# Weights of the experts rounded and split behind the SiLU, one turn earlier

**Profiler page.** How to read it: one execution, slowest core, us unless ns; L and a number is a source line. 1 busy time by engine, 2 the same in 40 slices (tenths; PEclk the granted TensorE clock), 3 DMA queues, 4 the chain that set the end, 5 groups by cost and what they waited for, 6 DMA issues and landing times.

```text
span 2124.7 us, 32645 instructions
## 1 busy us (share of the span) xinstructions
PE 1963.5 (92%) x11134; PEld 1674.0 (79%) x11134; DVE 1314.9 (62%) x3471; ACT 1086.3 (51%) x1989; POOL 1101.2 (52%) x1251
## 2 busy tenths in 40 slices
PE   6996899599999999999999999999999974998987
PEld 4665888578888888888888888888888864898854
DVE  5996566455576576575575665665765643565477
ACT  6874666444445454455454454554544532565753
POOL 6876666453255545645645545555445236575500
PEclk9998999899999999999999999999999987899999
DMA  8434888791032031120220310110200202899878
GB/s 282 154 119 150 280 285 286 262 306 41 1 100 79 22 99 40 61 87 23 90 80 21 99 40 21 60 41 21 60 11 21 80 11 75 236 330 310 283 243 278
DMA packets 236407, 270.09 MB, mean 127 GB/s; under 512 B 25489, under 2 KB 186322, under 8 KB 236242
## 3 DMA queue, kind: packets, MB, share of 16 engines
q1 hardware_dynamic: 199122, 192.40, 28.4%
q0 software_dynamic: 28672, 67.22, 9.4%
q10 hardware_dynamic: 8448, 8.39, 1.1%
HBM read 150.35 MB, written 117.57 MB: 126 GB/s over the span
## 4 chain that ended last, share of the span: by engine, by line
PE 67%; DVE 6%; DMA 2%; issue 2%; ACT 2%; POOL 2%; SPq 0%; ACTq 0%; DVEq 0%; POOLq 0%
PE attention_ring L1944 23%; PE attention_acc L1974 15%; PE attention_acc L1964 8%; PE attention_acc L2164 2%; PE attention_work L2020 2%; DMA home_room<-slot_rows 2%; PE attention_work L2037 2%; PE attention_work L2053 2%; PE attention_work L2057 2%; PE attention_ring L2154 2%; PE attention_acc L2154 2%; PE attention_ring L2189 2%; DVE attention_hid_l L1673 1%; PE attention_ring L2141 1%; PE attention_work L1932 1%
## 5 line engine op out<-in xcount | busy, mean ns | idle before, releaser
L1673 DVE TENSOR_TENSOR attention_hid_l<-attention_gelu,attention_hid_h 128x512 fp32r<-128x512 f32 x384 | 287.3, 748 | 487.1 <-ACT attention_gelu L1316 326.9
L1313 ACT ACTIVATE attention_hid_h<-attention_ring,home_b 128x512 fp32r<-128x512 f32 x384 | 264.3, 688 | 536.4 <-PE attention_ring L1944 536.0
L1316 ACT ACTIVATE attention_gelu<-attention_ring,home_b 128x512 f32<-128x512 f32 x384 | 261.6, 681 | 0.0
L1944 PE MATMUL attention_ring<-attention_n_t_h,home_w_h 128*128 128x512 f32 x512 | 204.0, 398 | 1.6 <-DVE attention_n_t_l L1665 1.6
L1974 PE MATMUL attention_acc<-attention_hid_h,home_w_h 128*128 128x512 f32 x512 | 201.2, 393 | 2.9 <-DVE home_room L1690 1.3
L1944 PE MATMUL attention_ring<-attention_n_t_h,home_w_l 128*128 128x512 f32 x512 | 199.8, 390 | 0.0
L1944 PE MATMUL attention_ring<-attention_n_t_l,home_w_h 128*128 128x512 f32 x512 | 199.5, 390 | 0.0
L1974 PE MATMUL attention_acc<-attention_hid_l,home_w_h 128*128 128x512 f32 x512 | 199.5, 390 | 0.0
L1974 PE MATMUL attention_acc<-attention_hid_h,home_w_l 128*128 128x512 f32 x512 | 199.3, 389 | 0.0
L1155 POOL DMA_INDIRECT home_room<-expert_rows,routing_slots x128 | 136.4, 1066 | 93.4 <-issue 53.6
L1203 POOL DMA_INDIRECT slot_rows<-attention_xn,attention_slot_at x120 | 123.6, 1030 | 94.7 <-DVE attention_meta_at L1608 62.8
(11 more groups left out here) (284 smaller groups left out, 5245.2 us busy)
## 6 DMA issues: line engine op xcount, KB each, us to landing
experts_w<-in_L_ffn_w SPq DMA_DIRECT2D x64, 256.0 KB, 4.0
expert_rows<-experts_y SPq DMA_DIRECT2D x64, 256.0 KB, 3.8
slot_rows<-const_zeros SPq DMA_DIRECT2D x16, 1024.0 KB, 10.4
token_rows<-const_zeros SPq DMA_DIRECT2D x16, 1024.0 KB, 9.8
home_room<-in_L_ffn_w SPq DMA_DIRECT2D x64, 256.0 KB, 4.7
home_room<-slot_rows SPq DMA_DIRECT2D x64, 256.0 KB, 4.5
final_y_rows<-token_rows SPq DMA_DIRECT2D x32, 512.0 KB, 7.2
dispatch_x_in<-in_L_attn_x SPq DMA_DIRECT2D x16, 512.0 KB, 5.8
```

Of the source, the lines that this page charges most:

```text
L1313: act.activation(hid[n % PARTS][0][:, :], ring[n % RING][:, :], ACT.Gelu, bias=b1[:, m, c:c + 1])
L1316: act.activation(gelu[n % GELUS][:, :], ring[n % RING][:, :], ACT.Gelu, bias=b1[:, m, c:c + 1]).then_inc(ring_free, 1)
L1673: dve.tensor_tensor(hid[n % PARTS][1][:, :], gelu[n % GELUS][:, :], hid[n % PARTS][0][:, :].bitcast(fp32), ALU.subtract).then_inc(hid_read ...
L1944: last = pe.matmul(ring[n % RING][:, :], w1[m][wp][:, k, c * P:(c + 1) * P], rows_t[xp][:, k, :], start=(q == 0), stop=(q == 2 * len(TERMS ...
```

**Starting point.**

| | us |
|---|---|
| median of 3 runs | 2133.68 (2133.31 to 2135.13) |
| profiled execution | 2126.41 |
| its span | 2124.7 |
| TensorE busy | 1963.5 (92%) |
| VectorE busy | 1314.9 (62%) |
| ScalarE busy | 1086.3 (51%) |
| GpSimd busy | 1101.2 (52%) |

**Reference program.**

```python
H, I, E, K, CAP = 256, 128, 64, 2, 256
xb = buf[:, :CAP]                                # (E, CAP, H) rows gathered by expert
gu = jnp.einsum('ech,ehf->ecf', xb, w13)
g, u = jnp.split(gu, 2, axis=-1)
hact = jax.nn.silu(g) * u
yb = jnp.einsum('eci,eih->ech', hact, w2)
```

**Modification.** In both experts stages, the rounding of the weights of an expert by ScalarE and their split by VectorE move from behind the work on the same expert's rows to behind the SiLU and the product of the expert two in front, which is earlier by that. TensorE's program, the loads and the buffers are the same. The first stage:

```diff
             gate(0)
+            round_weights(2)
             for e in range(EXPERTS):
                 if e + 2 < EXPERTS:
                     round_rows(e + 2)
-                    round_weights(e + 2)
                 if e:
                     copy_y(e - 1)
                 if e + 1 < EXPERTS:
                     gate(e + 1)
+                if e + 3 < EXPERTS:
+                    round_weights(e + 3)
                 if home and e % 8 == 7 and e // 8 < 6:
                     home.round(act, e // 8)
...
             gated(0)
+            split_weights(2)
             for e in range(EXPERTS):
                 if e + 2 < EXPERTS:
                     split_rows(e + 2)
-                    split_weights(e + 2)
                 if e + 1 < EXPERTS:
                     gated(e + 1)
+                if e + 3 < EXPERTS:
+                    split_weights(e + 3)
                 if home and e % 8 == 7 and e // 8 < 6:
                     home.subtract(dve, e // 8)
```

**After the run.** Change in run time: +0.68%.

The change makes the kernel slower: 2148.12 us median (2140.04 to 2152.13, 10 runs) against 2132.3 us (2129.14 to 2135.13, 10 runs), a ratio of 1.0068 with a 95% interval of 1.0052 to 1.0084, so 15.8 us between the medians. The profiled executions lie outside these ranges, 2156.72 us after and 2126.41 us before, so differences read from the two traces are about twice that between the medians (their spans differ by 30.3 us); they serve to place the loss and to show its make-up, not its size.

The account below looks back on a forecast made before the run. The weights' arrival was taken as already a limit in the first experts stage. A loss of 12 us there and 0 us in the second stage stood behind the forecast of 2146 us, 2131 to 2164 us in 8 of 10 cases.

Parts of the forecast that it names:

- The loads don't start earlier, the data are only asked for sooner: First experts stage: weights' load still waits behind a store for the output copy; data asked for about 1.7 us sooner.
- A longer ring costs 12 us: First experts stage: chain over two experts grows from 6.06 to 6.66 us, at most 19 us in all, counted as 12.
- a discount: First experts stage: at most 19 us cut to 12, as half the experts had no wait and a slower stage helps.
- A slower stage eases the load: First experts stage: running slower eases the weights' load; one reason to count 12 us, not 19; no size of its own.
- The stall behind the six MLP roundings stays at 2.35 us: First experts stage: six extra roundings (1.92 us) start later behind late weights, using up VectorE's 0.69 us saving; TensorE's stall unchanged.
- The second stage gives 0 us: Second experts stage: weights, loaded further ahead, fit ScalarE's 0.89 us idle before the rows' rounding; nothing changes, 0 us.
- The strongest way to the other side: First experts stage: loads land sooner, split-weight stalls shorten by a split each, clock holds, 2126 us; faster had chance 0.16.

**Why the prediction was right in its time, and wrong in terms of its sum.**

The forecast was 2146 us, slower, and the kernel took 2148.12 against 2132.3 us. The main cause of the loss is that in the first experts stage ScalarE, which works through its program in order, now comes to most experts' weights before they have landed, and what stands behind them has to wait: the rounding of the next rows and, once in eight experts, the rounding of a large MLP weight (the MLP rounding). TensorE stalls when their results are late. ScalarE's wait for that transfer rose from 17.2 to 55.8 us. With nothing but the load moved one turn earlier, the changed order took 2118.19 us against 2116.34 for the old one, a difference within the spread of the runs, where it had been 15.8 us.

**The loads don't start earlier, the data are only asked for sooner: held.** The load still stands behind a store that waits for the copy of an output: it was issued 0.40 us behind the copy's end before the change and 0.39 us after, with the store between them. The Trainium skill's page "DMA: Bandwidth & Descriptors", section "Anatomy of one DMA — SWDGE (gpsimd) path", says that DMA engines don't wait on semaphores, and that a wait is taken by the issuing sequencer ahead of dispatch; the trace agrees. Moving the load ahead in that queue was worth 30 us to the changed kernel.

**A longer ring costs 12 us: right in kind, wrong in how it was summed.** The sum followed the chain from the copy of an output over the load's issue, its landing and the roundings to the copy two experts on, 6.06 us, put a 0.60 us rounding of rows into it, and charged 0.30 us to every expert, less a discount. The chain did lengthen: after the change, the copies of two turns lay 6.07, 6.31, 7.00 and 6.49 us apart in one stretch (start of copies from 302.12 to 317.69). But it sets the pace only once the lead of the loads is used up. Before the change, 6.06 us was already more than two of TensorE's turns at full clock (2.77 us each), and yet its stalls in ordinary turns, those outside the six behind an MLP rounding, came to 1.1 us in the whole stage. After each long stall the loads are ahead again: in the stretch after the third, ScalarE waited 0, 0, 0.96, 1.13 and 2.12 us in the next turns, and TensorE was held (0.80 us) only at the end. The ordinary stalls summed to 9.4 us in place of 1.1. With the six stalls back at their old size, the kernel took 2142.6 us, 8.4 us above the kernel before run beside it, with what the second stage may cost in it: the term measured some 8 us, and 12 was forecast.

**A slower stage eases the load: not borne out.** The DMA share fell from 0.84 to 0.77, and the store's median time from issue to landing from 3.8 to 2.9 us, but the weights' load took 4.4 us, where it took 4.0. By the same page of the Trainium skill, section "Latency and other measured facts", a lighter load on HBM makes the fixed cost of a transfer smaller. The store's time agrees, the load's doesn't, and for the load the measurement decides. The discount for it was in the 12 us.

**The stall behind the six MLP roundings stays at 2.35 us: wrong, and the largest miss.** The prediction saw that these roundings would stand behind the late weights, but set only a 0.63 us rounding against a 0.69 us split. It left out the wait in front of that rounding, 2.67 us in the stretch shown. The six stalls took 23.1 us in place of 13.9. With the MLP roundings put ahead of the weights they were 13.6 us again, and the kernel took 2142.6 us, 5.5 less than with the whole change.

**TensorE's clock: left out of the sum.** The lower clock added 7.9 us to TensorE's busy time in the profiled pair.

So the total came out 2 us off partly by luck: the ordinary turns were put at 12 us and cost about 8, and the longer stalls with their clock were put at nothing and cost about 6.

**The second stage gives 0 us: held as far as it was measured.** With the change in the first stage alone the kernel took 2148.22 us, a ratio of 1.006 to the kernel before, against 1.0068 for the whole. Its stage times leave room for 1 to 3 us.

**The strongest way to the other side, loads that land sooner, so that the stalls shorten by a split each and the clock holds: right in the condition, not in the source of the gain.** With the load one turn earlier the changed kernel had five stalls of 1.68 to 1.73 us and one of 2.15, and the clock held behind all but that one. But the old order with the same load had six of 1.76 us: the order takes 0.03 to 0.08 us off such a stall, and not a split of 0.69. The time comes from the load, as the old order gains it as well (2116.34 us).

**What to carry to other kernels.**

Work may be moved ahead only as far as its data are; on an engine that works in order a wait for late data holds everything behind it, ready or not, so look for the load's issue and for what stands before it in its queue before moving its consumer. Where waits for a transfer already stand in the profile of an engine that is busy half of the time, they are worth a test for themselves: here one load's place in its queue was worth 17.8 us, with the consumers left alone. And a rare long item (one in eight turns) behind such a wait deserves its own sum: in the stretch shown it began 3.6 us behind the SiLU in place of 0.27, and the stall behind it grew from 2.35 to 4.74 us.

**What the runs showed of the hardware that was not expected.**

A stall of TensorE costs more than itself where the granted clock falls behind it, and its length alone didn't tell whether it would. With the load one turn earlier in the old order, TensorE stalled 1.76 us once in every 24.15 us, and the granted clock was 1.00 over 175 us; with the same load and the changed order, five stalls of 1.68 to 1.73 us kept 1.00 as well, and behind one of 2.15 us it was 0.79. In the kernel before, stalls of 2.17 to 2.35 us came 26.0 us apart, and the clock over the 8 us behind them was 0.79 after four of the six and 1.00 after two. After the change, the mean over the 8 us behind each of the six was 0.65 to 0.83; the shortest of these stalls was 1.97 us, with another of 2.6 us 9.3 us ahead of it. One stretch of before that fell and one that did not:

```profile
259.00:267.00 8.00, 8.00 (x49) 7.44 (x49) 3.54 (x8) 3.17 (x7) 3.34 (x4) 0.79 0.70 213
285.50:293.50 8.00, 8.00 (x58) 7.70 (x59) 5.13 (x10) 4.42 (x10) 4.60 (x5) 1.00 0.84 270
```

The stalls ahead of them were 2.34 and 2.33 us. In equal 8 us, TensorE got 49 products done behind the first and 58 behind the second, so by an estimate from these two rows such a fall costs 8 us times 9 of 58, 1.2 us, about half of the stall itself. This is part of why the earlier load helped the kernel before by more than its stalls: of the 13.1 us by which its first stage shortened in the traces, 8.7 are TensorE's busy time for the stage's 1,280 products, which fell from 190.05 to 181.33 us.
